# Full-row bias products, small bf16 marks and later weight splits in a token-sorting expert layer

**Profiler page.** One profiled execution on the slowest core, in us unless ns is written; L12 is line 12 of the kernel. 1 busy time (PEld: TensorE's weight loads), 2 busy tenths in 40 slices (PEclk: granted clock), 3 DMA queues, 4 the chain that ended last, 5 costly groups with the idle time before them and its releaser, 6 DMA issues.

```text
span 3619.6 us, 51143 instructions
## 1 busy us (share of the span) xinstructions
PE 2836.9 (78%) x17846; PEld 1938.4 (54%) x17846; DVE 2389.4 (66%) x3913; ACT 1796.7 (50%) x4152; POOL 1449.0 (40%) x951
## 2 busy tenths in 40 slices
PE   4778889888888898877679954788888888738990
PEld 3344555555445455544367742566666666527980
DVE  3999999999989989997463344345454455523336
ACT  3566666665666666654243343243444534423435
POOL 2665555555555555553034443112121221242006
PEclk7988899998888899988589975899999999868995
DMA  2033233123323331233322235343443433334224
GB/s 75 30 64 65 62 70 65 44 56 65 67 64 67 66 70 40 52 67 62 90 66 78 92 116 167 69 86 81 105 96 90 100 94 87 92 105 136 78 70 138
DMA packets 303888, 288.40 MB, mean 80 GB/s; under 512 B 78388, under 2 KB 275140, under 8 KB 300564
## 3 DMA queue, kind: packets, MB, share of 16 engines
q1 hardware_dynamic: 290678, 249.72, 28.4%
q0 software_dynamic: 12960, 35.41, 3.3%
HBM read 197.73 MB, written 87.29 MB: 79 GB/s over the span
## 4 chain that ended last, share of the span: by engine, by line
PE 50%; DVE 26%; issue 6%; ACT 5%; DMA 3%; POOL 3%; SPq 1%; DVEq 0%; POOLq 0%; ACTq 0%
DVE hs L487 8%; PE bank L337 6%; PE bank L175 3%; PE bank L183 3%; DVE nmaxC L508 3%; PE bank L1094 2%; DVE hs L498 2%; DVE topX L1846 2%; PE bank L2221 2%; PE bank L1765 2%; PE bank L2223 2%; PE bank L2222 2%; PE bank L1659 1%; PE bank L1095 1%; PE bank L1096 1%
## 5 line engine op out<-in xcount | busy, mean ns | idle before, releaser
L712 POOL TENSOR_TENSOR hs<-u,b_all 128x1024 f32<-128x1024 f32 x256 | 606.5, 2370 | 539.4 <-DVE hs L487 344.8
L487 DVE TENSOR_TENSOR_SCAN hs<-dA,hs 128x1024 f32<-128x1024 f32 x256 | 677.2, 2645 | 64.8 <-ACT dA L586 42.6
L337 PE MATMUL bank<-hs,ident 128*128 128x512 f32 x1024 | 574.8, 690 | 2.0 <-DVE hs L498 2.0
L586 ACT ACTIVATE dA<-delta,w_A_log 128x255 f32<-128x255 f32 x1024 | 433.7, 506 | 82.3 <-DVE hs L487 81.9
L595 ACT ACTIVATE bank<-bank,nmaxC 128x256 f32<-128x256 f32 x512 | 228.0, 445 | 335.2 <-DVE nmaxC L508 334.9
L498 DVE TENSOR_TENSOR hs<-hs,bank 128x1024 f32<-128x1024 f32 x256 | 312.5, 1221 | 25.5 <-DVE hs L487 0.5
L337 PEld LDWEIGHTS bank<-hs,ident 128*128 128x128 f32 x1024 | 203.1, 220 | 168.4 <-issue 154.5
L330 PE MATMUL bank<-bc,consts 96*128 96x256 bf16 x256 | 77.2, 302 | 166.1 <-DVE hs L498 165.6
L508 DVE TENSOR_REDUCE nmaxC<-bank 128x2 f32<-128x512 f32 x256 | 165.4, 685 | 53.1 <-PE bank L290 52.9
L513 DVE TENSOR_TENSOR probsC<-bank,keepT 128x512 f32<-128x512 f32 x256 | 164.3, 683 | 30.2 <-PE bank L298 29.9
L1846 DVE TENSOR_REDUCE topX<-bank 128x3 f32<-128x384 f32 x256 | 129.9, 551 | 78.2 <-PE bank L1630 78.0
(11 more groups left out here) (463 smaller groups left out, 7743.1 us busy)
## 6 DMA issues: line engine op xcount, KB each, us to landing
b_all<-scratch_b SPq DMA_DIRECT2D x64, 512.0 KB, 3.8
sorted_y<-y_tile SPq DMA_DIRECT2D x141, 128.0 KB, 1.7
scratch_q<-q_parts SPq DMA_DIRECT2D x96, 128.0 KB, 2.0
q_packed<-scratch_q SPq DMA_DIRECT2D x96, 128.0 KB, 4.7
scratch_q<-k_parts SPq DMA_DIRECT2D x96, 128.0 KB, 7.1
k_packed<-scratch_q SPq DMA_DIRECT2D x96, 128.0 KB, 4.9
x_tile<-sorted_x SPq DMA_DIRECT2D x71, 128.0 KB, 2.1
ctxT<-in_ctxT SPq DMA_DIRECT2D x32, 256.0 KB, 6.6
```

The lines of the kernel that those rows point to most:

```text
L337: i = nc.tensor.matmul(Y[half].t[:, :], ident[:, :], flat(hs[(g - 1) % 3][:, 2 * half:2 * half + 2, :]), start=state == 0, stop=state == N ...
L487: nc.vector.tensor_tensor_scan(flat(h[:, :, :]), flat(dA[g % 2][:, :, :]), flat(h[:, :, :]), 0.0, ALU.mult, ALU.add).then_inc(S("scanned"), 1)
L586: i = nc.scalar.activation(dA[(g + 1) % 2][:, d, 1:], delta[b % 2][:, d, 1:], ACT.Exp, scale=A[:, d, (g + 1) % NS:(g + 1) % NS + 1])
L712: nc.gpsimd.tensor_tensor(hs[(g + 2) % 3][:, :, :], u[b % 2][:, :, :], b_all[:, (g + 2) % 8, :].unsqueeze(1).broadcast_to([P, DT, T]), ALU ...
```

**Starting point.**

- median of 3 runs: 3629.07 us (3615.78 to 3636.34)
- the profiled execution: its time, its span: 3620.89 us, 3619.6 us
- first matmul of the shared expert, first bias product of the routed tiles: 1800.9 us, 1919.7 us
- bias products of the routed tiles, and of the shared expert: count, rows, median of one: 70 (first product), 33, 0.384 us; 32, 33, 0.382 us
- TensorE busy over the span, mean granted clock: 78%, 0.869

**Reference program.**

```python
def _L0_ffn_ref(x, gate_w, expert_bias, sw1, sb1, sw2, sb2, rw1, rb1, rw2, rb2):
    ...
    xf = x.reshape(-1, d)
    sh = jax.nn.gelu(xf @ sw1 + sb1, approximate=False) @ sw2 + sb2
    logits = xf @ gate_w.T + jax.lax.stop_gradient(expert_bias)
    topv, topi = jax.lax.top_k(logits, TOP_K)
    w = jax.nn.softmax(topv, axis=-1)
    combine = jnp.sum(jax.nn.one_hot(topi, N_ROUTED, dtype=xf.dtype) * w[..., None], axis=1)
    h = jax.nn.gelu(jnp.einsum('td,edh->eth', xf, rw1) + rb1[:, None, :], approximate=False)
    out_e = jnp.einsum('eth,ehd->etd', h, rw2) + rb2[:, None, :]
    routed = jnp.einsum('te,etd->td', combine, out_e)
    return (sh + routed).reshape(b, s, d)
```

**Change tried.** Biases and their ones have 128 partitions instead of 33, zero outside partitions 0 and 32. The one-hot marks are made by VectorE alone, in three instructions for each of a group's eight picks, from a bf16 copy of the counting row; ScalarE and GpSimd make none. The order of the list is different: fewer shared tiles ahead of the search, one to every second group of marks, and the routed weights split after it, one beside each of the last shared tiles. Every expert gets at least one tile.

```diff
-                self.is_lane = [new(f"is_lane{i}", [P, 8, P], BF16) for i in range(2)]
-                self.is_tile = [new(f"is_tile{i}", [P, 8, N], BF16) for i in range(2)]
-                self.of = [new(f"of{i}", [P, 2, 8, N], BF16) for i in range(2)]
+                if marks is None:
+                    marks = new("marks", [P, 2, 8, P + 2 * N], BF16)
+                self.is_lane = [marks[:, i, :, 0:P] for i in range(2)]
+                self.of = [marks[:, i, :, P:P + 2 * N].rearrange("p j (s n) -> p j s n", s=2) for i in range(2)]
...
-                step(v.tensor_scalar(self.tiles_f[:, :], self.tiles_i[:, :], 0.0, None, ALU.add))
+                step(v.tensor_scalar(self.tiles_f[:, :], self.tiles_i[:, :], 1.0, None, ALU.max))
...
             def vector_marks(self, q):
-                nc.vector.tensor_tensor(self.is_tile[q % 2][:, :, :], self.counting[:, 0:N].unsqueeze(1).broadcast_to([P, 8, N]),
-                                        self.tile_f[:, at].unsqueeze(2).broadcast_to([P, 8, N]), ALU.is_equal).then_inc(self.s("marked_"), 1)
-                nc.vector.tensor_tensor(self.is_lane[q % 2][:, :, :], self.counting[:, :].unsqueeze(1).broadcast_to([P, 8, P]),
-                                        self.lane_f[:, at].unsqueeze(2).broadcast_to([P, 8, P]), ALU.is_equal).then_inc(self.s("marked_"), 1)
-            def scalar_marks(self, q):
-                nc.scalar.activation(self.of[q % 2][:, 0, :, :], self.is_tile[q % 2][:, :, :], ACT.Copy, scale=self.lane[:, 0:1]).then_inc(self.s("laned_"), 1)
-            def gpsimd_marks(self, q):
-                nc.gpsimd.tensor_tensor(self.of[q % 2][:, 1, :, :], self.is_tile[q % 2][:, :, :],
-                                        self.tile_no[:, 8 * q:8 * q + 8].unsqueeze(2).broadcast_to([P, 8, self.N]), ALU.mult).then_inc(self.s("numbered_"), 1)
+                for j in range(8):
+                    at = slice(8 * q + j, 8 * q + j + 1)
+                    v.tensor_scalar(self.is_lane[q % 2][:, j, :], self.count_b[:, :], self.lane_f[:, at], None, ALU.is_equal)
+                    v.tensor_scalar(self.of[q % 2][:, j, 0, :], self.count_b[:, 0:N], self.tile_f[:, at], self.lane[:, 0:1], ALU.is_equal, ALU.mult)
+                    i = v.tensor_scalar(self.of[q % 2][:, j, 1, :], self.count_b[:, 0:N], self.tile_f[:, at], self.tile_no[:, at], ALU.is_equal, ALU.mult)
+                i.then_inc(self.s("marked_"), 1)
...
-            biases = sb("biases0", [33, 2, E, D], F32R)
-            biases_raw = x_sum[0:33, BATCH // 2:, :, :].rearrange("p b t d -> p (b t d)").rearrange("p (l e d) -> p l e d", l=2, e=E)
-            ones = sb("ones0", [33, P])
-            ones_r = sb("ones0r", [33, P], F32R)
+            biases = sb("biases0", [P, 2, E, D], F32R)
+            biases_raw = x_sum[:, BATCH // 2:, :, :].rearrange("p b t d -> p (b t d)").rearrange("p (l e d) -> p l e d", l=2, e=E)
+            ones = sb("ones0", [P, P])
+            ones_r = sb("ones0r", [P, P], F32R)
...
                     if b % 4 == 3:
                         yield "c", b // 4
-                    if b >= 2 and b % 2 == 0:
-                        yield "s", b // 2 - 1
+                        if b < BATCH - 1:
+                            yield "s", b // 4
                 yield "ranks", 0
-                yield "s", 7
-                yield "w", 0
-                yield "s", 8
+                yield "s", 3
+                yield "s", 4
                 yield "places", 0
-                yield "w", 1
                 for q in range(8):
                     yield "marks", q
-                    if q < 7:
-                        yield "s", 9 + q
-                    if 0 < q < 6:
-                        yield "w", q + 1
+                    if q % 2:
+                        yield "s", 5 + q // 2
                 yield "index", 0
-                yield "s", BATCH
-                yield "s", BATCH + 1
+                for s in range(9, BATCH + 2):
+                    yield "s", s
+                    if s - 9 < E0:
+                        yield "w", s - 9
```

More of the change, by code:

```diff
@@ L853, in program, with __init__ @@
         class Places:
-            def __init__(self, sb, pre, n_experts, n_tiles, room):
+            def __init__(self, sb, pre, n_experts, n_tiles, room, marks=None):
                 self.pre, self.E, self.N = pre, n_experts, n_tiles
@@ L878, in __init__ @@
                 self.expert, self.expert_i = new("expert", [1, N]), new("expert_i", [1, N], I32)
-                self.counting, self.tile_no, self.lane = new("counting", [P, P]), new("tile_no", [P, K]), new("lane", [P, 1])
-                self.is_lane = [new(f"is_lane{i}", [P, 8, P], BF16) for i in range(2)]
-                self.is_tile = [new(f"is_tile{i}", [P, 8, N], BF16) for i in range(2)]
-                self.of = [new(f"of{i}", [P, 2, 8, N], BF16) for i in range(2)]
+                self.counting, self.count_b, self.tile_no, self.lane = (new(n, shape, dt) for n, shape, dt in (
+                    ("counting", [P, P], FP32), ("count_b", [P, P], BF16), ("tile_no", [P, K], FP32), ("lane", [P, 1], FP32)))
+                if marks is None:
+                    marks = new("marks", [P, 2, 8, P + 2 * N], BF16)
+                self.is_lane = [marks[:, i, :, 0:P] for i in range(2)]
+                self.of = [marks[:, i, :, P:P + 2 * N].rearrange("p j (s n) -> p j s n", s=2) for i in range(2)]
                 self.token, self.x_index = new("token", [P, N]), new("x_index", [P, N], U32)
@@ L955, in vector_tables @@
                 dve.wait_ge(self.s("place_dma_"), 48)
+                v.tensor_copy(self.count_b[:, :], self.counting[:, :])
                 v.tensor_tensor(self.past[:, :, :], self.counting[0:1, 0:self.N].unsqueeze(2).broadcast_to(each),
@@ L964, in vector_marks @@
             def vector_marks(self, q):
-                at, N = slice(8 * q, 8 * q + 8), self.N
-                dve.wait_ge(self.s("place_dma_"), 48)
+                v, N = nc.vector, self.N
                 dve.wait_ge(self.s("found_"), q - 1)
-                dve.wait_ge(self.s("numbered_"), q - 1)
-                dve.wait_ge(self.s("laned_"), q - 1)
-                nc.vector.tensor_tensor(self.is_tile[q % 2][:, :, :], self.counting[:, 0:N].unsqueeze(1).broadcast_to([P, 8, N]),
-                                        self.tile_f[:, at].unsqueeze(2).broadcast_to([P, 8, N]), ALU.is_equal).then_inc(self.s("marked_"), 1)
-                nc.vector.tensor_tensor(self.is_lane[q % 2][:, :, :], self.counting[:, :].unsqueeze(1).broadcast_to([P, 8, P]),
-                                        self.lane_f[:, at].unsqueeze(2).broadcast_to([P, 8, P]), ALU.is_equal).then_inc(self.s("marked_"), 1)
-            def scalar_marks(self, q):
-                act.wait_ge(self.s("marked_"), 2 * q + 1)
-                act.wait_ge(self.s("found_"), q - 1)
-                nc.scalar.activation(self.of[q % 2][:, 0, :, :], self.is_tile[q % 2][:, :, :], ACT.Copy, scale=self.lane[:, 0:1]).then_inc(self.s("laned_"), 1)
-            def gpsimd_marks(self, q):
-                pool.wait_ge(self.s("marked_"), 2 * q + 1)
-                pool.wait_ge(self.s("found_"), q - 1)
-                nc.gpsimd.tensor_tensor(self.of[q % 2][:, 1, :, :], self.is_tile[q % 2][:, :, :],
-                                        self.tile_no[:, 8 * q:8 * q + 8].unsqueeze(2).broadcast_to([P, 8, self.N]), ALU.mult).then_inc(self.s("numbered_"), 1)
+                for j in range(8):
[4 more added lines that the diff above has]
+                i.then_inc(self.s("marked_"), 1)
             def tensor_find(self, k, q):
@@ L993, in tensor_find @@
                     k.free = self.s("index_"), 1
-                pe.wait_ge(self.s("marked_"), 2 * q + 2)
-                pe.wait_ge(self.s("laned_"), q + 1)
-                pe.wait_ge(self.s("numbered_"), q + 1)
+                pe.wait_ge(self.s("marked_"), q + 1)
                 for j in range(8):
                     i = nc.tensor.matmul(k.t[:, 0:2 * self.N].rearrange("p (s n) -> p s n", s=2), self.is_lane[q % 2][:, j, :],
-                                         self.of[q % 2][:, :, j, :], start=q == 0 and j == 0, stop=q == 7 and j == 7)
+                                         self.of[q % 2][:, j, :, :], start=q == 0 and j == 0, stop=q == 7 and j == 7)
                 i.then_inc(self.s("found_"), 1)
@@ L1012, in retire @@
                 retire({name + self.pre: last for name, last in (
-                    ("begun_", 1), ("picked_", 2), ("ranked_", 1), ("place_", 15), ("table_", 3), ("marked_", 16), ("laned_", 8),
-                    ("numbered_", 8), ("found_", 8), ("tokens_", 1), ("index_", 2), ("place_dma_", 48))})
+                    ("begun_", 1), ("picked_", 2), ("ranked_", 1), ("place_", 15), ("table_", 3), ("marked_", 8),
+                    ("found_", 8), ("tokens_", 1), ("index_", 2), ("place_dma_", 48))})
         def second_phase():
@@ L1331, in scalar_program @@
```

(6 more changed lines are left out.)

**Effect.** Faster: a run takes 1.3% less time than it did.

After the change the kernel takes 3583.51 us (median of four runs, 3580.32 to 3587.31), beside 3625.74 us for the kernel before: ratio 0.9868, 95% interval 0.983 to 0.9905.

A forecast was written before the change was run, and what follows sets the result against it. TensorE was taken to bound the routed tiles and VectorE the search before them. 3629 - 49 (tiles) - 8 (search and shared expert) = 3572 us, 3556 to 3594 in 8 cases of 10.

The forecast's parts named there:

- 49 us from the tiles: Routed tiles: steps around each of 140 bias products fall from 0.85 to 0.50 us with 128 rows, saving 49 us.
- TensorE stayed the bound: Routed tiles: at about 2.2 us a tile TensorE still sets the pace; VectorE, ScalarE and GpSimd need under 1.3 each.
- The rival: Routed tiles keep 2.89 us each, float32 switch causing long steps; splits behind search add 24 us: 3653 us; slower overall 0.02.
- 8 us off the stage ahead of the tiles: Search and shared expert before the routed tiles: 8 us less, between 20 off and 10 more.
- the price of the marks: Search, VectorE: 24 small instructions at 0.10 to 0.15 us each, 2.4 to 3.6 us a group against 3.0 before.
- The splits behind the search: After the search: seven weight splits with GpSimd's 3.4 us each move there; the rival counts 24 us added.

**Why the prediction was right in its sum, and wrong about the stage ahead of the tiles.**

The main cause of the measured outcome is the row count of the bias products in the routed tiles: with biases of 128 partitions as the only change the kernel took 3573.86 us beside 3619.79 us (ratio 0.9864), and the tiles 160.4 us instead of 208.4. With all the rest of the change and biases of 33 partitions it took 3631.68 us (ratio 1.0031), and the tiles 208.4 us. So the bias products carry the gain, and the rest as a whole gives none.

- **49 us from the tiles: right in its mechanism, measured 46.9.** The prediction read the steps from start to start around a 33-row bias product (0.31, 0.31, 0.23 us), took the last phase's tiles, which have no bias, as the model of what would remain (0.17, 0.21, 0.12), and multiplied the difference of 0.35 by 140. Measured were 0.14, 0.20 and 0.12 around the bias product, and 2.23 us a tile against 2.2 predicted. That the size came out so close is in part luck. A difference of 0.39 us would give 55 us; about 7 us of it are lost again, because the turns of a gathered tile start 0.07 us later on average than before and then step by 0.17 us instead of 0.14. The prediction had no term for that. TensorE stayed the bound nearly all of the time, as predicted (39.77 us busy in a window of 40); what holds those turns isn't shown, the profile names nothing that releases them.
- **The rival, that the long steps belong to the switch between float32 turns and rounded products: wrong.** With the turns left as they were the steps fell. A bias product of 64 rows with no turn beside it stepped by 0.31 us, and products of 65 and 96 rows right behind a turn stepped by 0.20. What counts here is whether a product among products of 128 rows uses at most 64. The Trainium skill, page "TensorEngine Tiling (Array Packing)", section "Tiling Modes", states that the array can be split by rows into tiles of 64 or 32, and under "Key Properties" that "Changing tiling mode (not just tile) drains the TensorE". The runs agree so far that the limit lies between 64 and 65 rows and that the neighbours on both sides of the product are long. That a product of few rows changes the mode, and that the loss is a drain, no run shows; the trace has only an idle weight load of 0.16 us.
- **8 us off the stage ahead of the tiles, from GpSimd's clearing of the biases to the first turn of a routed tile: wrong, it got 3.7 us longer (131.8 to 135.5), though still between the 20 off and the 10 more that were given for it.** The step that failed is the price of the marks: 24 small instructions at 0.10 to 0.15 us, 2.4 to 3.6 us a group, against 3.0 us for the two large ones. The small ones step by 0.16 and 0.21 us, 4.64 us a group. And the 3.0 us hold only for the four groups that started beside a weight split on GpSimd; over all eight the large ones took 2.4 us. So the marks cost VectorE about 8 x (4.64 - 2.4) = 18 us more, where the prediction expected about none. Measured: with the marks of three engines in the new order the stage took 119.3 us instead of 135.5, and beside each other that kernel took 3570.36 us and the whole change 3583.9 us.
- **The splits behind the search: the price was seen.** The prediction's rival added 24 us for them. From the index to the first turn the stage grew by 28 us, from 4.9 to 33.2 us; but that stretch also holds the last nine steps of the shared expert's list, seven of which used to stand between the groups of marks. The order as a whole saved 4.9 us, as the table shows.

What made up the +3.7 us can be read from kernels that each add one part, cut at VectorE's first mark and at its last instruction of the index, which ends the search (one profiled execution each, in us):

| | before | with biases of 128 rows | and the new order, marks by three engines | and the small marks: the whole change |
|---|---|---|---|---|
| clearing of the biases to first mark | 77.6 | 72.1 | 59.5 | 59.7 |
| first mark to index | 49.2 | 48.4 | 27.9 | 42.6 |
| index to first turn | 4.9 | 3.7 | 31.8 | 33.2 |
| stage | 131.8 | 124.2 | 119.3 | 135.5 |

The rows gave 7.6 us, the order 4.9, and the small marks took 16.2. The first of these holds an unknown part of the clock, which was higher in that execution; with the new order and the small marks on both sides, 128 rows instead of 33 gave 4.1 us (139.6 to 135.5).

The sum came out within its range (3572 us predicted, 3583.51 measured) because the large term was read from rows of the same kind of product in the same kernel. That the mispriced marks did not spoil it is luck: the stage's other two parts, 7.6 and 4.9 us, for which the prediction had no numbers of their own, gave back most of the 16.2 us that the marks took.

**What to carry to other kernels.**

In a stream of matmuls of 128 rows look at the steps from start to start, not at durations: a product of 33 rows cost 0.85 us with its neighbours here, where one of 65, 96 or 128 rows cost about 0.5. Padding the thin operand with zeros made nothing dearer that the traces show: clearing the biases took 3.50 us with 33 partitions and 3.51 us with 128. An instruction on a small tile has to be priced by a step of its own shape; splitting two large instructions into 24 small ones needs that price first. And a price that was read beside other work (2.95 us a group of marks here, with a split on GpSimd) doesn't hold without that work (1.9 to 2.3 us).

**What the runs showed of the hardware that was not expected.**

- The limit is sharp: 64 rows step like 33 (0.31 us, and 0.23 for the next product), 65 rows like 128 (0.20 and 0.12).
- On VectorE a bf16 instruction of 70 elements with two operands read per partition steps by 0.21 us, one of 128 elements with a single such operand by 0.16 us; the shorter one is the slower, and no run shows why. The Trainium skill, page "VectorE: DVE Perf Modes", section "The TRN2 errata — SBUF-src ops pay a fixed extra latency per instruction", says that many small tiles pay a fixed cost each. That agrees with VectorE's 4.64 us for 24 small instructions, where its two large ones took 1.9 to 2.95 us. By its table, (58 + 128 / 4) cycles at 0.96 GHz, the longer one would take about 0.09 us, an estimate from that page, which itself notes that this row of the table comes out too short for a single instruction; the measured 0.16 decides.
